# Reordering the loads and statistics of pass 1 and halving K of two tiles of pass 2

### What is the reference?

```python
# per core: x is [8192, 1024] float32; 16 heads of 64, 64 features
n = layernorm(x)
q, k, v = n @ Wq + bq, n @ Wk + bk, n @ Wv + bv
qp = relu(per head q @ rw) + 1e-6
kp = relu(per head k @ rw) + 1e-6
kv = sum over tokens of kp^T v                  # per head, 64 x 64
o  = (qp @ kv) / (qp . kp.sum(tokens) + 1e-6)
x  = x + layernorm(o @ Wo + bo)
n  = layernorm(x)
p  = n shifted by one token (zeros first)
r  = sigmoid((mu_r * n + (1 - mu_r) * p) @ W_r.T)
ka = square(relu((mu_k * n + (1 - mu_k) * p) @ W_k.T))
x  = x + layernorm(r * (ka @ W_v.T))
```

### What does the change do?

In pass 1 the pieces of Wq and Wo alternate between two buffers, are requested two pieces ahead, and steps 1 to 14 of G take one piece each (two in steps 7 and 8), where steps 1 to 8 took two each. The statistics of units 4 to 7 are made by ScalarE (a mean pass and a square pass) and those of units 8 to 15 by VectorE within step 1. The small stores of the reciprocal deviations are issued by ScalarE after steps 1, 5, 9 and 13. The loads of bo and wv and the first broadcast move by a step or two. In pass 2, K of tiles 0 and 15 is computed in two halves of 256 tokens: a unit holds two blocks of 128 features for one half, so it still has 512 columns in a bank, but sixteen matmuls 256 wide. Relu of tile 15 is done by ScalarE, relu of tile 0 by VectorE ahead of xr, and the squares come after.

```diff
...
+    STAGES = sorted([(s, 1) for s in range(1, 15)] + [(7, 5), (8, 5)])
+
     def staged(s, t):
-        if 1 <= s <= 8 and t in (1, 5):
-            return 6 + 2 * s + t // 4
-        return None
+        return 8 + STAGES.index((s, t)) if (s, t) in STAGES else None
...
         WV = wc
+        stgC = f32(RWO)[:, 3072:4096]
         rwbd = RRW.rearrange("p (c f) -> p c f", c=NCH)
...
                 return stg[:, n, :], sem["wst%d" % n], 16
-            return boB[:, :], sem["wstB"], 16 * (n - 7)
+            if n % 2 == 0:
+                return boB[:, :], sem["wstB"], 16 * (n // 2 - 3)
+            if n < 23:
+                return stgC, sem["wstC"], 16 * (n // 2 - 3)
+            return boB[:, :], sem["wstB"], 16 * 9
+
+        def halved(i):
+
+            return i == 0 or i == NT - 1
+
+        def kunit(i, c):
+
+            if halved(i):
+                h, b = c // 4, 2 * (c % 4)
+                return kact[:, b:b + 2, 256 * h:256 * h + 256]
+            return kact[:, c, :]
...
             def k_b(i, c):
-                if c == 0:
+                if halved(i):
+                    if c == 0:
+                        pe.wait_ge(sem["xk0"], 8 if i == 0 else 16)
+                    if c == 4:
+                        pe.wait_ge(sem["xk"], 8 * (i + 1))
+                elif c == 0:
                     pe.wait_ge(sem["xk"], 8 * (i + 1))
-                    if i == 0:
-                        pe.wait_ge(sem["wfl"], 64)
+                if c == 0 and i == 0:
+                    pe.wait_ge(sem["wfl"], 64)
                 if i + 1 < NT:
...
                 b = 4 + (2 * c + 2) % 3
+                if halved(i):
+
+                    sl = slice(256 * (c // 4), 256 * (c // 4) + 256)
+                    for j in range(2):
+                        e = 2 * (c % 4) + j
+                        for kd in range(NCH):
+                            ins = pe.matmul(
+                                bank(b)[:, 256 * j:256 * j + 256],
+                                WF[:, kd, e * 128:(e + 1) * 128],
+                                xk[:, kd, sl],
+                                start=(kd == 0), stop=(kd == NCH - 1))
+                    ins.then_inc(sem["pkf"], 1)
+                    return
                 for kd in range(NCH):
...
                 v.wait_ge(*xload(u))
-                if u >= 4:
-                    v.wait_ge(sem["mvs"], u - 3)
+                if 4 <= u < 12:
+                    v.wait_ge(sem["mvs"], min(u - 3, 4))
+                elif u >= 12:
+                    v.wait_ge(sem["mvs"], u - 7)
                 for h in range(2):
...
                     return
-                v.wait_ge(sem["bst"], 2 * u + 2)
+                v.wait_ge(sem["bst"], 2 * (u if u < 4 else u - 4) + 2)
                 v.bn_aggr(mv[:, u, :], bst[:, u % 4, :, :]
...
                 sl = slice(4 * j, 4 * j + 4)
-                v.wait_ge(sem["mvs"], 4 * j + 4)
+                v.wait_ge(sem["mvs"], 4 if j == 0 else 4 * j)
                 v.tensor_scalar(negm[:, sl], mv[:, sl, 0], -1.0, None, OP.mult
...
                 v.wait_ge(sem["rs"], j + 1)
-                v.wait_ge(sem["ngm"], j + 1)
+                if j == 1:
+                    v.wait_ge(sem["xsm"], 4)
+                else:
+                    v.wait_ge(sem["ngm"], 1 if j == 0 else j)
                 v.tensor_tensor(nmr[:, sl], negm[:, sl], rstd[:, sl], OP.mult
...
             x_neg(0)
-            for u in range(4, 8):
-                x_stat(u)
-                x_mean(u)
-                if u == 4:
+            for t in range(4):
+                k_out(t)
+                if t == 0:
                     x_nmr(0)
-                k_out(u - 4)
-                k_max(u - 4)
-            x_neg(1)
+                k_max(t)
             for t in range(4):
...
                 k_max(8 + t)
-            x_nmr(1)
             for t in range(4):
                 k_out(4 + t)
-                x_stat(8 + t)
+                if t == 0:
+                    x_nmr(1)
                 k_max(4 + t)
-                x_mean(8 + t)
-            x_neg(2)
             for s in range(1, NS):
...
                         k_out(k_of(s, t))
-                    if t % 2 == 0:
+                    if s == 1:
+                        x_stat(8 + t)
+                    elif t % 2 == 0:
                         x_stat(4 * (s + 2) + t // 2)
-                    if t == 0:
+                    if s == 1 and t == 5:
+                        x_nmr(2)
+                    if s > 1 and t == 0:
                         x_nmr(s + 1)
...
                         k_max(k_of(s, t))
-                    if t % 2 == 0:
+                    if s == 1:
+                        x_mean(8 + t)
+                        if t == 3:
+                            x_neg(2)
+                    elif t % 2 == 0:
                         x_mean(4 * (s + 2) + t // 2)
...
                                       ).then_inc(sem["b2e"], 1)
-                    if s == 12 and t == 6:
+                    if s == NS - 1 and t == 6:
                         v.wait_ge(sem["bos"], 1)
...
                     v.wait_ge(sem["pvf"], 4 * i)
-                v.tensor_scalar(kact[:, c, :], bank(4 + (2 * c + 2) % 3),
+                p = bank(4 + (2 * c + 2) % 3)
+                if halved(i):
+                    p = p.rearrange("p (j t) -> p j t", j=2)
+                v.tensor_scalar(kunit(i, c), p,
                                 0.0, None, OP.max).then_inc(sem["kr"], 1)
...
                 v.wait_ge(sem["kr"], 8 * i + c + 1)
-                v.tensor_tensor(kact[:, c, :], kact[:, c, :], kact[:, c, :],
-                                OP.mult).then_inc(sem["ks"], 1)
+                a = kunit(i, c)
+                v.tensor_tensor(a, a, a, OP.mult).then_inc(sem["ks"], 1)
...
                     d_of(i, 3)
-                for c in range(NCH):
-                    if 0 < i < NT - 1:
-                        xk_of(i, c)
-                    else:
+                    for c in range(NCH):
                         xk_half(i, c, 1)
...
                 for c in range(NCH):
+                    if 0 < i < NT - 1:
+                        xk_of(i, c)
+                for c in range(NCH):
+                    if i == 0:
+                        kr_of(i, c)
                     xr_of(i, c)
+                    if i == 0 and c > 0:
+                        q_norm(1, c - 1)
+                if i == 0:
+                    q_norm(1, 7)
                 v.wait_ge(sem["xk"], 8 * (i + 1))
...
                               ).then_inc(sem["hcol"], 1)
-                for c in range(NCH):
-                    kr_of(i, c)
-                    if c > 0:
-                        ks_of(i, c - 1)
-                        if i + 1 < NT:
+                if 0 < i < NT - 1:
+                    for c in range(NCH):
+                        kr_of(i, c)
+                        if c > 0:
+                            ks_of(i, c - 1)
                             q_norm(i + 1, c - 1)
-                if i + 1 < NT:
                     q_norm(i + 1, 7)
-                ks_of(i, 7)
+                    ks_of(i, 7)
+                else:
+                    for c in range(NCH):
+                        ks_of(i, c)
                 if i > 0:
...
                 sl = slice(4 * j, 4 * j + 4)
-                sc.wait_ge(sem["mvs"], 4 * j + 4)
+                if j == 1:
+                    sc.wait_ge(sem["xss"], 4)
+                else:
+                    sc.wait_ge(sem["mvs"], 4 if j == 0 else 4 * j)
                 sc.activation(rstd[:, sl], mv[:, sl, 1], AF.Ln,
-                              scale=1.0, bias=lneps[:, 0:1]
+                              scale=1.0 / D if j == 1 else 1.0,
+                              bias=lneps[:, 0:1]
                               ).then_inc(sem["lnA"], 1)
...
                               scale=-0.5).then_inc(sem["rs"], 1)
+
+            def x_stat(u):
+
+                sc.wait_ge(*xload(u))
+                sc.wait_ge(sem["wsum"], 8)
+                if u > 4:
+                    sc.wait_ge(sem["xss"], u - 4)
+                sc.activation(junk[:, 1, :], xslot(u), AF.Copy,
+                              scale=-1.0 / D, accum_out=negm[:, u:u + 1]
+                              ).then_inc(sem["xsm"], 1)
+                sc.wait_ge(sem["xsm"], u - 3)
+                sc.activation(junk[:, 1, :], xslot(u), AF.Square,
+                              bias=negm[:, u:u + 1],
+                              accum_out=mv[:, u, 1:2]
+                              ).then_inc(sem["xss"], 1)
...
                 h_make(u)
+            for u in range(4, 8):
+                x_stat(u)
             x_rstd(1)
...
                 h_make(u)
-            x_rstd(2)
             sc.wait_ge(sem["feD"], 8)
...
                         fold_out(n, 1, WQ)
-                    if t % 2 == 0:
+                    if s == 1 and t == 4:
+                        x_rstd(2)
+                    if s == 1 and t >= 4:
```

(70 more changed lines are left out.)

### Where does the old version spend its time?

The page is one execution under the profiler, slowest core; times in us unless marked ns, Lnnn a source line. Parts: engine busy times, 40 slices in busy tenths (PEclk is TensorE's granted clock), DMA queues, the critical chain, the costliest instruction groups (busy, mean ns, idle before and its releaser), DMA issues.

```text
span 1720.9 us, 25479 instructions; the slowest of 8 cores (1688.9 to 1720.9 us)
## 1 busy us (share of the span) xinstructions
PE 1633.4 (95%) x7548; PEld 738.1 (43%) x7548; DVE 1135.8 (66%) x1784; ACT 856.0 (50%) x1485; POOL 333.2 (19%) x286
## 2 busy tenths in 40 slices
PE   4897998999999899999999999999999999999986
PEld 2343443444444344444444444444444444444433
DVE  5854675766655858567686676856768567685683
ACT  3322311221203557566575675756757557575553
POOL 1422332433353210120101201012010120101000
PEclk9898999999999999999999999999999999999998
DMA  9755455695539702442424423244232442324212
GB/s 247 170 121 105 149 123 129 179 117 134 80 57 165 130 13 44 129 121 41 127 44 129 127 41 121 44 129 128 41 120 44 129 128 42 120 43 123 98 26 98
DMA packets 123381, 178.64 MB, mean 104 GB/s; under 512 B 81008, under 2 KB 81008, under 8 KB 123248
## 3 DMA queue, kind: packets, MB, share of 16 engines
q1 hardware_dynamic: 109536, 134.56, 26.8%
q0 software_dynamic: 13712, 42.47, 16.0%
HBM read 168.58 MB, written 33.59 MB: 117 GB/s over the span
## 4 chain that ended last, share of the span: by engine, by line
PE 81%; DMA 8%; DVE 5%; issue 3%; ACT 2%; SPq 1%; DVEq 0%; POOL 0%; ACTq 0%; POOLq 0%
PE PS L300 37%; PE PS L559 12%; PE PS L424 12%; PE PS L331 9%; PE PS L317 8%; DMA RX<-x 6%; PE PS L431 2%; DMA RT<-xt 1%; DVE RYF L686 1%; DVE bst L644 1%; DVE RV L938 1%; ACT junk L1159 1%; SPq L1392 0%; SPq L1378 0%; DVE RWO L618 0%
## 5 line engine op out<-in xcount | busy, mean ns | idle before, releaser
L559 PE MATMUL PS<-RV,RST 128*128 128x512 bf16 x1024 | 245.0, 384 | 8.4 <-DVE RV L929 8.1
L317 PE MATMUL PS<-RW,RT 128*128 128x512 bf16 x1024 | 250.9, 392 | 1.5 <-DMA RT<-xt 1.4
L300 PE MATMUL PS<-RST,RV 128*128 128x512 bf16 x1024 | 232.0, 389 | 0.0
L856 DVE TENSOR_TENSOR RYF<-PS,boB 128x1024 f32<-128x1024 f32 x64 | 78.4, 1225 | 222.2 <-PE PS L300 220.0
L300 PE MATMUL PS<-RWC,RW 128*128 128x512 bf16 x1024 | 223.8, 379 | 0.7 <-DVE RYF L887 0.7
L300 PE MATMUL PS<-RWO,RT 128*128 128x512 bf16 x1008 | 222.9, 382 | 0.0
L424 PE MATMUL PS<-RT,RWQ 128*128 128x512 bf16 x960 | 210.8, 379 | 0.9 <-DVE RV L710 0.9
L1278 POOL TENSOR_TENSOR RKA<-RKA,RYF 128x512 f32<-128x512 f32 x128 | 147.8, 1155 | 317.4 <-DVE RYF L695 317.4
L1293 POOL TENSOR_TENSOR RT<-RT,rB 128x1024 bf16<-128x1024 bf16 x60 | 126.3, 2130 | 326.9 <-DVE RYF L909 282.3
L559 PEld LDWEIGHTS PS<-RV,RST 128*128 128x128 bf16 x1024 | 101.0, 99 | 132.7 <-issue 15.1
L317 PEld LDWEIGHTS PS<-RW,RT 128*128 128x128 bf16 x1024 | 102.2, 100 | 128.1 <-issue 21.0
(11 more groups left out here) (121 smaller groups left out, 1957.3 us busy)
## 6 DMA issues: line engine op xcount, KB each, us to landing
RX<-x SPq DMA_DIRECT2D x128, 512.0 KB, 7.3
out<-RYF SPq DMA_DIRECT2D x64, 512.0 KB, 6.1
RT<-xt POOLq DMA_DIRECT2D x62, 512.0 KB, 7.8
RST<-wkT SPq DMA_DIRECT2D x8, 512.0 KB, 17.0
boB<-wqT SPq DMA_DIRECT2D x8, 512.0 KB, 4.4
boB<-wo SPq DMA_DIRECT2D x8, 512.0 KB, 4.7
rB<-rsd SPq DMA_DIRECT2D x16, 256.0 KB, 3.2
RX<-wv POOLq DMA_DIRECT2D x4, 512.0 KB, 6.7
```

What stands on the lines that cost most here:

```text
L300: ins = pe.matmul(p[:, half * 512:(half + 1) * 512], lhs(kd), rhs(kd, half), start=(kd == 0), stop=(kd == NCH - 1))
L317: ins = pe.matmul(p, XT[j % 3][:, kd, i * 128:(i + 1) * 128], WP[:, kd, sl], start=(kd == 0), stop=(kd == NCH - 1))
L559: ins = pe.matmul(bank(b), WF[:, kd, c * 128:(c + 1) * 128], xk[:, kd, :], start=(kd == 0), stop=(kd == NCH - 1))
L856: v.tensor_tensor(YF[:, s % 2, :], pair(s % 2), boB[:, :], OP.add).then_inc(sem["ye"], 1)
```

### How long did it take before?

| what | value |
|---|---|
| time, median of 3 runs | 1713.71 us |
| all three runs | 1713.06, 1713.71, 1812.26 us |
| profiled execution, its own time | 1722.74 us |
| its span, slowest core (core 1) | 1720.9 us |
| spans of cores 0 to 7 | 1714.7, 1720.9, 1706.6, 1699.5, 1688.9, 1699.1, 1698.5, 1706.9 us |
| their granted clocks | 0.972, 0.973, 0.978, 0.979, 0.987, 0.983, 0.983, 0.982 |
| TensorE busy | 1633.4 us (95%) |
| VectorE busy | 1135.8 us (66%) |
| ScalarE busy | 856.0 us (50%) |
| GpSimd busy | 333.2 us (19%) |

### What happened to the run time?

Run time went down by 2.4%.

The kernel after takes 1671.23 us (median of four runs, 1670.44 to 1672.59) against 1713.38 us before: ratio 0.9759, 95% interval 0.974 to 0.9778, which is 42 us. In some executions of some kernels one die ran at a lower clock and took longer; medians in this text are over all executions, ratios over the undisturbed ones alone.

The account below looks back on a forecast made before the run. TensorE was taken to set the pace, busy 1633 of 1721 us on the slowest core. The terms 19 + 4 + 3 + 10 + 3 + 5 - 2 = 42 us took 1713.7 to 1672 us, range 1660 to 1690.

Parts of the forecast that it names:

- The small stores moved to ScalarE's queue, with weight pieces requested two deep behind x: Pass 1: stores no longer delay x and weight pieces in one queue, removing nearly all of TensorE's 12.0 and 7.3 us waits; 19 us.
- 4 more of the waits for pieces: Pass 1: about 4 of the other 5.9 us of TensorE's waits for centred pieces would go.
- a way to a slower kernel: Small packets hold up x from the other queue too and the deeper start costs 25 us: 1718 us; slower, chance 0.03.
- The clock, 10 us: Clock was 0.89 in the first stall's stretch; fewer idle gaps should give back about 10 us.
- The spread of the cores of before: Cores of the kernel before ranged from 1689 to 1721 us, taken as fitting stalls of this kind.
- The earlier load of wv: Loading wv earlier removes a TensorE wait of 2.9 us, counted as 3 us.
- K in halves in tile 0 of pass 2: K starts before all of xk is made, against a 3.8 us wait; 3 us, as VectorE's relu still follows xk.
- K in halves in the last tile: Pass 2's last tile: 4.3 us xk wait, ScalarE takes relu, shorter stall behind it; 5 us, part of it clock.
- The statistics shared with ScalarE: Pass 1 start: serial statistics on ScalarE gain nothing up to 66 us, eight in the first G stage crowd VectorE; 2 us lost.
- The strongest way to the other side: Serial ScalarE start and crowded first stage cost 10 us more, clock gives little: 1690 us; within 2%, chance 0.29.

Follow-up runs that it names:

- pass 2 half: Kernel before with only K of pass 2's first and last tile in 256-token halves, relu ahead of xr or on ScalarE; 1694.03 us, ratio 0.9936.
- pass 1 half: The whole change with K, relu, xr and squares of pass 2's two end tiles as in the kernel before; 1677.98 us, ratio 0.9852.

### Why was the prediction right in its sum, and where its steps failed?

The prediction was 42 us, from 1713.7 to 1672 us, and the measured gain is 42 us, to 1671.2 us. The sum was right, in part by luck: its largest term rested on a wrong cause, and other terms were mis-sized with opposite signs, so that the errors cancelled. By the two profiles, slowest core against slowest core, the part up to the start of O (the first output projection of pass 2) took 36.5 us less (562.3 to 525.9), the first tile 2.1 us more, the last tile 7.4 us less, and the steady tiles between them 9.8 us less. The last is not the change's, as said below, and the other three make 41.8 us. The terms of the prediction for these three were 34 us gained up to O (where 36.5 were measured), 3 gained in the first tile (2.1 lost), and 5 in the last (7.4).

- **The main cause.** In pass 1 two things meet. A store of 2048 single numbers holds up the loads of x beside it: they take 19 to 25 us to land, where the others of that stretch took 5 to 7 us in the kernel before, or 11 to 16 us beside the loads of the transposed x. And x has no lead over VectorE, because the loads of x stand behind a weight piece (128 rows of Wq or Wo) that is requested only when VectorE has centred the piece before it (taken its row means off), two pieces a step. Then TensorE stops for 7 to 15 us and its granted clock falls (0.85 at 129 to 172 us before, 1.00 there after). The change puts the pieces behind x, one a step. With the weight pieces alone put back as before, the kernel took 1688.2 us against 1667.7 us on the same chip: 20.5 us of the 42, the largest part. Taking only the other partner away, by moving the stores of the kernel before (and the first broadcast that reads them) to a later time, out of that stretch, made it 19 us faster by the medians (1695.9 against 1715.2 us) and 22 by the ratio (0.9874). So the long waits, of 10 us and more, need both. Either one alone leaves shorter ones: 5.1 to 7.4 us on each of the eight cores with the stores moved in time; and with the whole change, whose stores still lie in that stretch, 2.0 to 3.9 us on each core and one more of 3.8 to 6.9 us on three of them. Whether the new order of the pieces or their new pace counts for more, no run tells.

- **The small stores moved to ScalarE's queue, with weight pieces requested two deep behind x: 19 us, and 4 more of the waits for pieces.** The waits did fall by about that: those for centred pieces from 17.9 to 3.3 us, and a wait of 7.3 us that the prediction gave to K (the features) is gone; it was one of G (H^T times the features), for a bank that VectorE had not emptied while it stood at late statistics. A new wait of G of 5.6 us came in its place. But the first half of the cause was wrong. The kernel before with only its stores in ScalarE's queue took 0.9986 of the time (interval 0.9969 to 1.0002), and the whole change with the stores put back in the x queue 0.9773, within the noise of 0.9752 and 0.9759 with them moved. Even after the change an x load beside a store takes 24.9 us; the wait behind it is now 5.6 us instead of 12. That the small packets might hold up x from the other queue as well I had named only as a way to a slower kernel: it is what they do, and it cost nothing beyond what the kernel before paid. The depth of two is not needed either: one deep, behind x, gave 1671.2 against 1667.7 us. The step that failed is the reading of the stores' 23.1 us to landing as time that x loses only by standing behind them in one queue.

- **The clock, 10 us.** By the profile TensorE's busy time fell by 26 us. About 10 us of it is the steady part of pass 2, where the slowest core of before ran at 0.99 (4334 matmuls in 945 us) and another core of the same execution at 1.00 (4380, as after). That part is no effect of the change: with only the pass 2 half of the change, which leaves these tiles as they were, the slowest core of another chip has 4381 there. Of the other 16 us, 13.2 lie ahead of the start of O (busy 499.9 us before, 486.7 after) and 2.9 in the last tile, whose clock I had counted separately. So 13 us stand against the 10 of this term, which was somewhat small. The spread of the cores of before, which I took as a sign of stalls, was in part this dip of the clock: only cores 0 to 3 of that execution had it.

- **The earlier load of wv (the weight of V), 3 us.** The wait of 2.9 us is gone from the profile. It was not run alone.

- **K in halves in tile 0 of pass 2, 3 us.** The gain is there with the halving alone: from the start of O to the start of R (the product with W_r) 48.4 us instead of 52.4. With the whole change it is 54.5 us, 2 us more than before, and K's wait for its input xk is 6.1 us instead of 3.8. The step that failed is that the term left out what the change in pass 1 does to this tile: the transposes of h2, of which xk is made, now run beside weight loads that are still under way, and one of them took 11.7 us to land. The pass 1 half without the halving shows it alone: 56.4 us. These last weight loads were issued 22.0 us ahead of O both before and after, but took 35.5 us (median) to land instead of 31.6; why they are slower behind a faster pass 1, no run here shows. In the kernel before with nothing but its stores moved in time, the wait for xk grew as well: 7.5 to 9.6 us on the eight cores instead of 3.8 to 4.5.

- **K in halves in the last tile, 5 us.** Mis-sized: from R of tile 14 to the end took 105.1 us before and 97.7 us after, 7.4 us. TensorE's idle time fell by 4.6 us, which is the wait for xk (4.3 us) and one of 0.3 us behind relu, and its busy time by 2.9 us. The pass 2 half alone is 11 us faster (ratio 0.9936), where I had counted 8.

- **The statistics shared with ScalarE, 2 us lost.** With them put back on VectorE the kernel took 1665.2 us against 1667.7 us, with overlapping intervals. The sign may be right, and the size is not more than some 2 us.

By edits, the terms that were measured add up like this: 20.5 us for the pieces and their clock, 11 us for pass 2, and some 3 us of wv (from the profile), which is 34.5. The remaining 7 us or so are not assigned to a single edit. The pass 1 half alone gives 25 us by its ratio and the pass 2 half alone 11, together 36 against 42 for the whole; by the medians it is 29 and 13, together 41. With an interval of 6 us either way on the pass 1 half, this doesn't show that a part arises only when both are there. The strongest way to the other side, a serial start on ScalarE, did not happen: G's first unit ends at 62.4 us after against 66.0 us before.

### What carries over to other kernels?

When a load is late, look at what was issued within a few us of it on every queue, not only at what stands ahead of it in its own. Moving a scattered store to another issuing engine hid nothing here. Either issue it when the loads have a lead, or give the loads a lead by keeping anything that waits on compute behind them. After a gain in one stage, read the first waits of the next: here the first tile of pass 2 took 4 us longer with the pass 1 half alone, as its transposes met the weight loads.

### What was unexpected of the hardware?

- A store of 2048 separate 4-byte numbers, 8 KB, issued from ScalarE, in the kernel before with its stores moved to that queue, left the core's DMA traffic at 0 to 33 GB/s for 7.5 us while 1 MB of x loads waited on SyncE's queue. The store itself landed after 30 us, and after up to 42 us in the kernel after, beside 2 MB of loads of xt (the transposed x). What inside the DMA system is shared for those 7.5 us no run here shows.

- The transposes of h2 beside the last weight loads of pass 2. The chain of waits of the kernel after, core 3:

```profile
543.30 11.73 DMA RT<-RKB
```

  And its DMA issues of transposes from 538 to 560 us, then those of the kernel before from 570 to 600 us, when the loads had nearly ended (KB, median us to landing):

```profile
RT<-RKB SPq DMA_TRANSPOSE x4, 7.4
```

```profile
RT<-RKB SPq DMA_TRANSPOSE x4, 3.6
```

  The median went from 3.6 to 7.4 us, and the longest stood on the path to xk.

- K with 256-token halves issues twice as many matmuls for the same columns. The instructions of TensorE in time, last tile, kernel after:

```profile
1613.73 14.14 PE L585 MATMUL PS<-RV,RST 128*128 128x256 bf16 x128
```

  That is 14.14 us for 128 of them, 0.110 us each, against 8 units of 1.73 us, or 13.8 us, for the 64 of 512 tokens that they replace: the halving costs 0.3 us.
